# Moving each stage's entry work ahead of the border in a two-layer graph transformer kernel

## The edit

Banks, split weights and transposed activations become shared over all stages. At the end of the attention, of the experts of layer 0 and of the convolution, tiles 0 to 2 are transposed and split as soon as they are normalized, and the first product is run over the left half of the nodes for both blocks of output features and over the right half for one; the other block's right half comes behind the border. The first weights are split before the border too. For the heads, the transposes of the projection and of the head biases, and the split of the first key and query weights, go into the last expert. The biases of layer 1's experts are loaded and transposed in the convolution; the loads of the routers stay behind the border. The attention's last weighted sum gets a bank of its own, and the last expert's sums of layer 1 are added and stored tile by tile. The spare matmuls become 5 at the ends of the experts of layer 0 and of the convolution, 5 ahead of layer 1's last products, and none at the end of the attention.

```diff
+EARLY = 3
+def turn_early(pe, nc, g, entry):
+    pe.wait_ge(entry.xn, EARLY)
+    for k in range(KB):
+        for t in range(EARLY):
+            mm = nc.tensor.transpose(g.fm[k][:, 1, t * R:(t + 1) * R], g.xn[:, t, k * P:(k + 1) * P], g.ident[0:R, 0:R])
+    mm.then_inc(entry.turned, 1)
+def turn_late(pe, nc, g, entry, t):
+    pe.wait_ge(entry.xn, t + 1)
+    for k in range(KB):
+        mm = nc.tensor.transpose(g.rt[t - EARLY][:, k * R:(k + 1) * R], g.xn[:, t, k * P:(k + 1) * P], g.ident[0:R, 0:R])
+    mm.then_inc(entry.turned, 1)
+def first_product(pe, nc, g, entry, half, f):
+    at = slice(half * CH, (half + 1) * CH)
+    tiles = 1 if half == 0 else T - EARLY + 1
+    if half:
+        pe.wait_ge(entry.low, 1)
+        if entry.needs_whole:
+            pe.wait_ge(entry.whole, 1)
+    pe.wait_ge(entry.high, tiles)
+    pe.wait_ge(entry.w_hi, 1)
+    mm = product(pe, nc, [(g.fm[f][:, half, 0:CH], at)], KB, lambda i, k: g.w_parts[i][:, 0, k, f * P:(f + 1) * P], lambda j, k: g.xT_parts[j][:, k],
+                 left_low=(entry.w_lo, 1), right_low=(entry.low, tiles))
...
 # attention, TensorE
-            aggregate(T - 1)
-            pe.wait_ge(edges_turned, T)
-            spare_matmuls(nc, g, aux[2])
+            pe.wait_ge(used, GH * T)
+            turn_early(pe, nc, g, entry)
+            aggregate(T - 1)
+            turn_late(pe, nc, g, entry, T - 2)
+            pe.wait_ge(zeros, 6)
+            for f in range(KB):
+                first_product(pe, nc, g, entry, 0, f)
+            pe.wait_ge(agg_made, T - 1)
+            turn_late(pe, nc, g, entry, T - 1)
+            first_product(pe, nc, g, entry, 1, 0)
...
 # experts, SyncE: the store
+            if top2:
+                for t in range(T):
+                    sp.wait_ge(rt_free, (E + 1) * BANKS + t + 1)
+                    sp.dma_start(rows(out)[:, t], g.x1[:, t]).then_inc(stored, 16)
+                sp.wait_ge(stored, 16 * T)
...
 # experts, VectorE, layer 0: the end
+                dve.wait_ge(g.proj_hi, 1)
+                nc.vector.tensor_tensor(projT[1], aux[:].rearrange("p (k m) -> p k m", k=KB), projT[0].bitcast(F32), ALU.subtract).then_inc(g.proj_lo, 1)
+                for t in range(EARLY):
+                    add_last(t)
+                    last_variance(t)
+                    if t:
+                        last_standard(t - 1)
+                add_last(EARLY)
+                last_standard(EARLY - 1)
+                last_variance(EARLY)
+                add_last(T - 1)
+                last_variance(T - 1)
+                split_early_low(dve, nc, g, after)
+                for t in range(EARLY, T):
+                    last_standard(t)
+                for t in range(EARLY, T):
+                    split_late_low(dve, nc, g, after, t)
...
 # experts, TensorE: the beginning
-            pe.wait_ge(pads, 2)
-            hidden(0, 0, 0, first=True)
+            first_product(pe, nc, g, entry, 1, 1)
             pe.wait_ge(gate_in, GATE_IN)
...
 # convolution, SyncE: between the loads of the vectors and of the feed-forward weights
+            for m in range(2):
+                sp.dma_start(par[:, m], inp[f"L1_ffn_expert_b{m + 1}"]).then_inc(par_in, 16)
...
 # convolution, TensorE: the beginning and the end
             spread_edges_from(AGG0, 0, KB, g.xn_parts)
+            pe.wait_ge(par_in, 32)
+            for m in range(2):
+                for k in range(KB):
+                    at = (m * KB + k) * E
+                    mm = nc.tensor.transpose(aux[:, at:at + E], par[:, m, k * P:(k + 1) * P], g.ident[0:E, 0:E])
+            mm.then_inc(par_mm, 1)
             pe.wait_ge(w_lo, 1)
             to_rows(0, KB, aggT, wg[0], DH, block_of(AGG0))
...
-            spare_matmuls(nc, g, aux)
+            spare_matmuls(nc, g, aux, 5)
+            for u in (H3 + HB - 2, H3 + HB - 1):
+                pe.wait_ge(fm_free[u % 2], u // 2 + 1)
+            turn_early(pe, nc, g, entry)
+            first_product(pe, nc, g, entry, 0, 0)
+            turn_late(pe, nc, g, entry, T - 2)
+            first_product(pe, nc, g, entry, 0, 1)
+            turn_late(pe, nc, g, entry, T - 1)
+            first_product(pe, nc, g, entry, 1, 0)
```

More of the change, by code:

```diff
@@ L109, in rest, with first_weight_low @@
     return engine.tensor_tensor(lo[at], whole[at], hi[at].bitcast(F32), ALU.subtract)
+def first_weight_low(dve, nc, g, entry, whole):
+    dve.wait_ge(entry.w_hi, 1)
+    hi, lo = (x[:, 0] for x in g.w_parts)
+    nc.vector.tensor_tensor(lo, whole[:], hi.bitcast(F32), ALU.subtract).then_inc(entry.w_lo, 1)
 def product(pe, nc, outs, blocks, left, right, left_low=(), right_low=(), more=False):
@@ new lines, in first_weights_high @@
+def first_weights_high(act, nc, g, entry, whole):
+    for m in range(3):
+        nc.scalar.copy(g.w_parts[0][:, m], whole[m][:]).then_inc(entry.w_hi, 1)
+def turn_early(pe, nc, g, entry):
[9 more added lines that the diff above has]
+    mm.then_inc(entry.turned, 1)
@@ new lines, in whole_early, with whole_late, split_early_low @@
+def whole_early(act, nc, g, entry):
+    act.wait_ge(entry.low, 1)
+    for k in range(KB):
+        ins = nc.scalar.copy(g.xT[:, k, 0:EARLY * R], g.fm[k][:, 1, 0:EARLY * R])
+    ins.then_inc(entry.whole, 1)
+def whole_late(act, nc, g, entry, t):
+    act.wait_ge(entry.low, t - EARLY + 2)
+    to, src = late_columns(g, g.xT, t)
+    nc.scalar.copy(to, src).then_inc(entry.whole, 1)
+def split_early_low(dve, nc, g, entry):
+    dve.wait_ge(entry.high, 1)
+    for k in range(KB):
+        at = (slice(None), k, slice(0, EARLY * R))
+        ins = nc.vector.tensor_tensor(g.xT_parts[1][at], g.fm[k][:, 1, 0:EARLY * R], g.xT_parts[0][at].bitcast(F32), ALU.subtract)
+    ins.then_inc(entry.low, 1)
@@ new lines, in split_late_low @@
+def split_late_low(dve, nc, g, entry, t):
+    dve.wait_ge(entry.high, t - EARLY + 2)
+    to, src = late_columns(g, g.xT_parts[1], t)
+    nc.vector.tensor_tensor(to, src, late_columns(g, g.xT_parts[0], t)[0].bitcast(F32), ALU.subtract).then_inc(entry.low, 1)
+def first_product(pe, nc, g, entry, half, f):
[9 more added lines that the diff above has]
+                 left_low=(entry.w_lo, 1), right_low=(entry.low, tiles))
+    if half:
+        mm.then_inc(entry.fm_done, 1)
@@ L244, in count_mix_and_attend @@
         agg = dst_space[:, 4 * N:4 * N + 2 * D].rearrange("p (b h o) -> p b h o", b=2, h=GH)
-        cnt = [a.ps(f"cnt{t}", [P, BANK]) for t in range(T)]
-        aux = [a.ps(f"aux{i}", [P, BANK]) for i in range(3)]
+        cnt = [g.fm[0][:, 0], g.fm[0][:, 1], g.fm[1][:, 0], g.fm[1][:, 1], g.rt[0][:]]
+        aux = [g.rt[1][:], g.rt[2][:], g.aux[:]]
         x_in, edges_in, gat_in, mix_in = (a.sem(n) for n in ("x_in", "edges_in", "gat_in", "mix_in"))
@@ L305, in _ @@
             nc.gpsimd.memset(g.h[:, :, :, GO:GO + 1], 1.0).then_inc(zeros, 1)
+            for part in range(2):
+                nc.gpsimd.memset(g.xT_parts[part][:, :, N:NF].bitcast(F32), 0.0).then_inc(zeros, 1)
             own.add(nc.gpsimd.memset(g.minus_half[:], -0.5))
@@ L515, in _ @@
             weigh(T - 1)
+            for t in range(1, EARLY):
+                standard(t)
             finish(T - 2)
[L517 to L520, removed]
+            split_early_low(dve, nc, g, entry)
+            standard(T - 2)
+            first_weight_low(dve, nc, g, entry, g.first_w[0])
             dve.wait_ge(edges_mm, T)
             nc.vector.tensor_reduce(g.deg[:], aux[1][0:R, DEG:DEG + T * T].rearrange("p (t s) -> p s t", t=T), AX.X, ALU.add)
+            finish(T - 1)
+            split_late_low(dve, nc, g, entry, T - 2)
+            standard(T - 1)
+            split_late_low(dve, nc, g, entry, T - 1)
         @block.scalar
@@ L772, in __init__ @@
         self.xT = a.sb("xT", [P, KB, NF])
-        self.edges = a.sb("edges", [R, T, NF])
+        self.xT_parts = a.parts("xT", [P, KB, NF])
+        self.w_parts = a.parts("w", [P, 3, KB, D])
+        self.fm = [a.ps(f"fm{i}", [P, 2, BANK]) for i in range(2)]
+        self.rt = [a.ps(f"rt{i}", [P, BANK]) for i in range(3)]
+        self.aux = a.ps("aux", [P, BANK])
+        self.all_edges = a.sb("edges", [P, T, NF])
+        self.edges = self.all_edges[0:R]
         self.deg = a.sb("deg", [R, T])
@@ L782, in __init__ @@
         self.var_ready, self.rstd_ready = a.sem("var_ready"), a.sem("rstd_ready")
+class Entry:
+    def __init__(self, a, whole):
+        self.xn, self.turned, self.high, self.low, self.whole, self.w_hi, self.w_lo, self.fm_done = (
+            a.sem(n) for n in ("xn", "turned", "high", "low", "whole", "w_hi", "w_lo", "fm_done"))
+        self.needs_whole = whole
 def share_attention(g, a):
@@ L840, in share_layer1, with spare_matmuls, run_experts @@
     g.att = a.sb("att", [R, T, D])
-def spare_matmuls(nc, g, bank):
-    for _ in range(SPARE_END):
+def spare_matmuls(nc, g, bank, n):
+    for _ in range(n):
         nc.tensor.matmul(bank[:, 0:P], g.ones[:], g.ones[:], start=True, stop=True)
-def run_experts(nc, inp, g, layer):
```

(150 more changed lines are left out.)

178 lines of the change are left out of this document (85 added, 93 removed).

## What the kernel has to compute

```python
edge_index = stack([src, dst])
xn = layernorm(x)
x = x + L0_gnn(xn, src, dst) + L0_mix(xn)      # graph attention, 4 heads; linear mix, 8 heads
x = x + L0_ffn(layernorm(x))                   # 8 experts, softmax gate, all experts summed
xn = layernorm(x)
x = x + L1_gnn(xn, edge_index) + L1_mix(xn)    # three graph convolutions; kernelized attention, 8 heads, and its feed-forward part
x = x + L1_ffn(layernorm(x))                   # 6 experts, the best 2 of them weighted
return x
```

## The kernel as it stood

| | before |
|---|---|
| time, median of 3 | 729.99 us (727.29 to 730.35) |
| profiled execution | 733.21 us, span 731.5 us |
| PE (TensorE matmul) busy | 680.5 us, 93% |
| DVE (VectorE) busy | 471.3 us, 64% |
| ACT (ScalarE) busy | 375.1 us, 51% |
| POOL (GpSimd) busy | 239.6 us, 33% |
| mean granted TensorE clock | 0.956 |

### Its profile

The page is one execution under the profiler, slowest core; times in us unless marked ns, Lnnn a source line. Parts: engine busy times, 40 slices in busy tenths (PEclk is TensorE's granted clock), DMA queues, the critical chain, the costliest instruction groups (busy, mean ns, idle before and its releaser), DMA issues. The chain is left out here.

```text
span 731.5 us, 13045 instructions
## 1 busy us (share of the span) xinstructions
PE 680.5 (93%) x4789; PEld 657.2 (90%) x4789; DVE 471.3 (64%) x971; ACT 375.1 (51%) x633; POOL 239.6 (33%) x220
## 2 busy tenths in 40 slices
PE   5999999799899999789999999999789999979995
PEld 5999999699899999789999999999789788978994
DVE  7999998998275565646456456556725533647663
ACT  6977776862255654356546546546313231335451
POOL 1031030011443330584364364364423021164420
PEclk9999999898599999799999999999989999989999
DMA  4000001000352200121021021010034200032101
GB/s 131 18 1 1 2 1 70 0 2 1 96 152 72 72 0 1 42 71 37 29 65 36 29 65 36 29 36 0 1 101 127 88 1 1 1 95 75 57 0 36
DMA packets 31975, 30.66 MB, mean 42 GB/s; under 512 B 5021, under 2 KB 29780, under 8 KB 31935
## 3 DMA queue, kind: packets, MB, share of 16 engines
q1 hardware_dynamic: 31935, 30.13, 14.0%
HBM read 29.47 MB, written 0.65 MB: 41 GB/s over the span
## 5 line engine op out<-in xcount | busy, mean ns | idle before, releaser
L645 PE MATMUL count_cnt<-count_src_space,count_dst_space 125*125 125x313 bf16 x800 | 112.3, 302 | 8.2 <-DVE count_src_space L363 6.4
L645 PEld LDWEIGHTS count_cnt<-count_src_space,count_dst_space 125*125 125x125 bf16 x800 | 109.0, 139 | 10.5 <-DVE count_src_space L363 7.1
L109 DVE TENSOR_TENSOR ffn_hid_lo<-ffn_hid,ffn_hid_hi 128x628 fp32r<-128x628 f32 x56 | 52.1, 934 | 63.3 <-ACT ffn_hid L1109 63.2
L360 DVE TENSOR_SCALAR count_dst_space<-count_node_no,count_dst_f 125x626 bf16<-125x626 f16 x160 | 54.6, 385 | 0.1
L109 POOL TENSOR_TENSOR heads_w_lo<-first_head_raw,heads_w_hi 128x512 fp32r<-128x512 f32 x32 | 45.7, 1441 | 15.2 <-ACT heads_w_hi L1478 15.1
L109 POOL TENSOR_TENSOR heads_kT_lo<-heads_kT,heads_kT_hi 128x628 fp32r<-128x628 f32 x16 | 24.7, 1542 | 67.7 <-ACT heads_kT L1499 67.7
L1109 ACT ACTIVATE ffn_hid_hi<-ffn_fm,g_affine 128x628 fp32r<-128x628 f32 x32 | 28.0, 875 | 33.3 <-PE ffn_fm L1177 31.7
L109 POOL TENSOR_TENSOR ffn_w_lo<-ffn_raw,ffn_w_hi 128x512 fp32r<-128x512 f32 x21 | 28.6, 1372 | 40.9 <-DVE ffn_w_hi L971 40.9
L542 ACT ACTIVATE count_src_space<-count_away,count_field,count_neg_field 125x314 bf16<-125x314 f16 x75 | 42.0, 638 | 0.0
L172 POOL TENSOR_SCALAR g_rstd<-g_mv 125x1 f32<-125x1 f32 x15 | 4.4, 290 | 113.8 <-DVE g_mv L165 113.7
L109 POOL TENSOR_TENSOR ffn_w_lo<-first_w,ffn_w_hi 128x512 fp32r<-128x512 f32 x21 | 27.8, 1331 | 37.3 <-DVE ffn_w_hi L971 36.0
(11 more groups left out here) (400 smaller groups left out, 1938.8 us busy)
## 6 DMA issues: line engine op xcount, KB each, us to landing
first_w<-in_L_ffn_expert_w SPq DMA_DIRECT2D x9, 256.0 KB, 4.4
ffn_raw<-in_L_ffn_expert_w SPq DMA_DIRECT2D x9, 256.0 KB, 2.8
first_w<-in_L_ffn_W SPq DMA_DIRECT2D x8, 256.0 KB, 4.7
ffn_raw<-in_L_ffn_W SPq DMA_DIRECT2D x8, 256.0 KB, 2.8
first_head_raw<-in_L_mix_Wk SPq DMA_DIRECT2D x8, 256.0 KB
first_head_raw<-in_L_mix_Wq SPq DMA_DIRECT2D x8, 256.0 KB
first_head_raw<-in_L_mix_Wv SPq DMA_DIRECT2D x8, 256.0 KB
first_head_raw<-in_L_mix_Wo SPq DMA_DIRECT2D x8, 256.0 KB, 3.3
```

The lines of the kernel that those rows point to most:

```text
L109: return engine.tensor_tensor(lo[at], whole[at], hi[at].bitcast(F32), ALU.subtract)
L360: ins = nc.vector.tensor_scalar(hot_dst[:, i, :], node_no[:], dst_f[:, c:c + 1], None, ALU.is_equal)
L645: mm = nc.tensor.matmul(cnt[t][0:R, 0:LO], hot_dst[:, i, t * R:(t + 1) * R], hot_src[:, i, 0:LO], start=first, stop=last)
```

## Timing with the edit

New time over old: 1.0205, so slower.

| | before | after |
|---|---|---|
| time, median | 728.85 us (727.29 to 730.35, 4 runs) | 743.86 us (742.65 to 744.71, 4 runs) |
| ratio, 95% interval | | 1.0205 [1.0173, 1.0237] |
| profiled execution | 733.21 us, span 731.5 us | 742.65 us, span 740.7 us |
| PE busy | 680.5 us, 93% | 675.3 us, 91% |
| mean granted TensorE clock | 0.956 | 0.955 |

The kernel became 2% slower, against a forecast of 726 us in a range of 718 to 732.5. The profiled execution of before took about 4 us more than the median of its runs, so the two traces differ by 9.2 us of span where the medians differ by 15.0.

The account below looks back on a forecast made before the run. With TensorE busy 93%, its standstills and slow running at stage borders and after its last matmul were what counts. 11.2 us saved less 8 lost, about 3, or 4 with sooner clock recovery, gave 726 us, range 718 to 732.5.

Parts of the forecast that it names:

- 11.2 us saved at the borders and at the store: Sum of forecast savings: first experts 3.7, heads 4, second experts 0.5, store 3 us.
- a wait for the experts' biases in the convolution: After the convolution's first products, late bias loads stop TensorE about 6 us; restarting at the lower clock costs 2 more.
- a better clock: At the borders the clock may recover sooner, raising the net saving from about 3 to 4 us.
- The gain at the first border: Entering the first experts, transposes and split wait (about 3.2 us) disappear; of some 5.5 us, 3.7 kept because of router loads.
- The gain at the heads: Entering the heads, 4.4 us of transposes and waiting shrink; VectorE's tile chain, which gains work, limits the gain to about 4.
- The second experts: Entering the second experts, the router's five loads eat nearly everything, leaving a gain of 0.5 us.
- The stores per tile: At the kernel's end, storing per tile starts the 625 KB some 3 us earlier, saving 3 us.
- 736 us at worst: Strongest opposite case: convolution bias wait 8 us, 4 us of lower clock behind it, borders giving back only 6: 736 us.

## Looking back

### Why the prediction was wrong

The forecast was 726 us, made of 11.2 us saved at the borders and at the store, 8 us lost to a wait for the experts' biases in the convolution, and 1 us of a better clock. The kernel took 743.86 us, 15 us more than before. Two steps failed. The wait was priced too low: with the lower clock behind it and the transposes it cost 13.7 us, not 8. And the 11.2 us of gains were not there: without that wait the kernel took 729.75 us, as long as the kernel before.

**The main cause is the wait for the biases in the convolution.** TensorE stands 11.45 us for two loads of 6 KB that were queued behind six vectors, each copied to all 125 rows (125 KB), then works for a while at 1.2 GHz (a granted clock of 0.50). With only these two loads issued earlier, right behind the first weights, the wait is gone and the kernel takes 729.75 us, 1.0007 [0.998, 1.0034] of before. With only this bias part put into the kernel before, that one takes 741.5 us, 1.0136 [1.0093, 1.018] of before, with nearly the same wait of 11.54 us. Between the convolution's first product and its second aggregation lie 16.1 us before, 29.8 us after, 16.4 us with the loads ahead, and 29.8 us with the bias part alone.

**The mechanism of the loss was right and its size was not.** The prediction let the biases land 2 to 4 us after the last vector's issue, which gave a wait of about 6 us and 2 us of lower clock. Counted from the convolution's first product, TensorE comes to the transposes as forecast (9.0 us before and after), and the last vector's issue ends as forecast (12.3 us behind it in both). But the biases' own issue then ends at 547.36, and TensorE goes on only at 554.15, 6.8 us later. In the kernel before, the same two loads stood first in the queue at the border into the second experts and let it go on 1.3 us after their issue (issued until 645.39, transposes at 646.69). So the term that was mis-sized is the landing behind queued loads: 8.2 us behind the last vector's issue (545.95 to 554.15) and not 2 to 4, a wait of 11.45 us and not 6. The lower clock took 1.7 us more in the products behind the wait (8.8 against 7.1 us), near the 2 forecast, and the transposes themselves 0.5.

**The gain at the first border, 3.7 us, was not there.** The transposes and the wait for the split, 3.2 us in the trace before, did go away. But TensorE then stands 1.23 us for the router's loads, which still start behind the border, and its next work runs at the low clock: 4.37 us for the router's product instead of 2.25, and 6.1 us for the first expert's second product (197.69 to 203.80) instead of 3.8. The second expert starts at 203.8 us. The profiled execution of before came to it at 207.9, but there the sum ahead of the border and the first products ran at a granted clock of 0.50; another execution of the same code, in the kernel with only the bias part put in, came to it at 203.7. The low clock moved from ahead of the first products to behind them.

**The gain at the heads, 4 us, was given back inside the stage.** Times here are counted from the last sums of layer 0, so that the first border does not enter (288.0 us in the trace before, 284.1 after). The first product of the queries starts at 15.6 us instead of 20.8. But the sums of the keys' squares on TensorE come at 26.9 us, after a wait of 7.29 us for VectorE, and before they came at 25.0; in the kernel with only the bias part put in, whose code here is the old one, at 23.8. So up to there the entry lost 2 to 3 us. The prediction had named VectorE's chain as the limit; what it did not have is that this chain gets longer. In the timeline of the kernel before, the rows there are these:

```profile
304.61 1.49 DVE L109 TENSOR_TENSOR layer_xn_lo<-g_xn,layer_xn_hi 125x1280 fp32r<-125x1280 f32 x1
306.01 0.17 DVE L1383 COPY heads_feature<-g_xn 125x5 f32<-125x5 f32 x1
...
306.57 1.42 DVE L1389 TENSOR_TENSOR layer_att<-g_xn,first_head_bo 125x256 f32<-125x256 f32 x4
308.25 1.53 POOL L109 TENSOR_TENSOR heads_kT_lo<-heads_kT,heads_kT_hi 128x628 fp32r<-128x628 f32 x1 [5.86 <-ACT heads_kT L1499]
308.77 0.74 PE L123 MATMUL heads_fm<-heads_xT_hi,heads_w_hi 128*128 128x314 f32 x4
```

In the kernel after they are these:

```profile
298.56 2.44 DVE L110 TENSOR_TENSOR layer_xn_lo<-g_xn,layer_xn_hi 125x1280 fp32r<-125x1280 f32 x1
299.75 4.13 POOL L110 TENSOR_TENSOR heads_kT_lo<-heads_kT,heads_kT_hi 128x628 fp32r<-128x628 f32 x2
300.91 1.50 DVE L1538 COPY heads_feature<-g_xn 125x5 f32<-125x5 f32 x1
...
303.98 1.55 POOL L110 TENSOR_TENSOR heads_qT_lo<-heads_qT,heads_qT_hi 128x628 fp32r<-128x628 f32 x1
304.09 5.13 DVE L1544 TENSOR_TENSOR layer_att<-g_xn,first_head_bo 125x256 f32<-125x256 f32 x4
...
309.14 1.87 DVE L1550 TENSOR_TENSOR heads_k_sum<-heads_k_sq 128x628 f32<-128x628 f32 x1
```

Before, these three groups of VectorE took 3.1 us, while GpSimd stood idle for 5.86 us. After, GpSimd splits the keys and then the queries at the same time, because they now come early, and the same groups take 9.1 us. GpSimd's splits of the keys stretch too, from 1.53 us each to 4.13 for two; those of the queries do not (1.55 and 1.52). The old code does the same when the two engines meet. In the kernel with only the bias part put in, the products ran at the full clock, the keys came sooner, and GpSimd began to split them just behind the start of the four additions:

```profile
302.15 0.16 DVE L1364 COPY heads_feature<-g_xn 125x5 f32<-125x5 f32 x1
...
302.71 4.15 DVE L1370 TENSOR_TENSOR layer_att<-g_xn,first_head_bo 125x256 f32<-125x256 f32 x4
302.92 1.63 POOL L109 TENSOR_TENSOR heads_kT_lo<-heads_kT,heads_kT_hi 128x628 fp32r<-128x628 f32 x1 [4.57 <-ACT heads_kT L1480]
...
307.63 1.25 PE L1572 MATMUL heads_aux<-heads_minus,heads_k_sum 128*125 128x1 f32 x10 [0.70 <-DVE heads_k_sum L1376]
```

The additions took 4.15 us instead of 1.42, and the copy ahead of them, with GpSimd still idle, 0.16. This makes the overlap the likely cause; no run was made to take it away. With the bias loads ahead, putting the keys' sum first on VectorE moved TensorE's wait to VectorE's next result (7.60 us), and that kernel took 728.5 us against 729.75, with intervals that overlap. How much of the stage's time is the change's is not settled to better than some 2.5 us: from the last sums of layer 0 to the convolution's first product two executions of the old code took 250.8 and 248.2 us, and two of the changed code 249.6 and 251.5.

The Trainium skill bears on this in "SBUF — State Buffer", section "Who interferes with whom": "A DVE instruction with two SBUF inputs contends with a GpSimd instruction that reads SBUF". The trace agrees as far as it goes: the split with two such inputs takes 2.44 us instead of 1.49 while GpSimd reads.

**The second experts were forecast to gain 0.5 us and lost about 3.** From the convolution's spare matmuls to the last sums of layer 1 they take 82.3 to 82.4 us, and 79.3 before. With work moved ahead of it the border comes later: the first load behind it is issued 9.9 us behind the start of the spare matmuls (659.00), and 4.5 before (644.76). The router's loads are issued until 661.1, and TensorE, which has little left to do there, stands 3.44 us for them and goes on at the low clock (4.07 us against 2.28 for the router's product). With the bias loads ahead, moving that product behind the first expert's second product took the wait away, but the low clock then fell on the second expert's first products, and the kernel took 728.34 us against 729.75, with intervals that overlap.

**The stores per tile were right**: from the last sums of layer 1 to the end it is 9.2 us instead of 11.9, a gain of 2.7 us where 3 were forecast. The better clock, 1 us, did not come: the mean granted clock was 0.955 against 0.956 in the two profiled executions.

So without the bias wait the change is worth nothing that can be measured: some 3 us won at the store, about 3 lost in the second experts, and nothing that can be seen at the other two borders. The prediction named the right danger and gave it 736 us at worst; it fell short of the 743.86 because even there the borders give back 6 us, which did not come, and the wait with its lower clock costs 12 us and not 13.7.

### What to carry to other kernels

When work is moved to an earlier place, ask for each of its inputs where its load stands in the queue, and do not price its landing by a quiet one: two loads of 6 KB behind spread vectors cost a wait of 11.45 us here, and none when they were issued ahead of them. A border's idle time is only won if the next input (a router's load, another engine's chain) also comes sooner; otherwise the wait moves a few instructions on, with the low clock behind it. Before a gain is read from slow rows of one trace, see whether another execution of the same code has them.

### What the runs showed of the hardware

- Two loads of 6 KB released TensorE 1.3 us after their issue at a quiet border, and 6.8 us after it behind six vectors spread to 125 KB each. The issue of such a vector itself took 1.0 to 2.3 us in the changed kernel.
- The granted clock ahead of the first border differed between executions of the same code: 0.50 from 179 to 198 us in one, 0.75, 0.50, 0.96 and 1.00 in turn in another. The second expert started 4.2 us apart.
- Instructions of VectorE took longer while GpSimd worked: a copy of 125x5 elements 1.50 us instead of 0.17, four additions of 125x256 5.13 us instead of 1.42, and 4.15 in another execution of the old code.
